# The second layer norm of a graph-and-experts kernel: other row sums, squares on ScalarE, and a tile normalised behind the next tile's sums

## The diff under test

The mean now comes from a sum that the addition of x accumulates as it goes (`accum_out`), scaled to the negative mean by a small VectorE operation. ScalarE squares the tile with that negative mean as bias, accumulates the row's sum, and takes the square root with 1/768 as scale and epsilon as bias. The squares are written over the aggregate of that tile, which is no longer needed. VectorE's program is changed in order: sums of tile t, then the normalisation of tile t - 1, then the search for the largest logits of tile t - 4 (before: of t - 3). The statistics have two buffers. The weights of expert 3, loaded over the aggregate, wait for the last square root. TensorE's and GpSimd's programs are as before, but for the constant epsilon. The hunks that only rename semaphores are left out.

```diff
--- before.py
+++ after.py
@@ -213,6 +213,11 @@
         ones_b = sb("ones_b", [P, P], BF16)
         before = sb("before", [P, P], BF16)
         zeros = sb("zeros", [P, 1])
+        eps = sb("eps", [P, 1])
+        s1 = sb("s1", [P, 2])
+        nmean = sb("nmean", [P, 2])
+        sq = sb("sq", [P, 2])
+        sd2 = sb("sd2", [P, 2])
         iota_p = sb("iota_p", [P, P], F16)
         iota_c = sb("iota_c", [P, 1])
         iota_x = sb("iota_x", [P, NX])
@@ -422,7 +427,7 @@
                 sp.dma_start(h2_dram[t * P:(t + 1) * P, :], xg[t % 2]).then_inc(h2_out[t % 2], 16)
             sp.wait_ge(res_done, NT)
             load_expert(2, 2)
-            sp.wait_ge(x1_ready, NT)
+            sp.wait_ge(sd2_ready, NT)
             load_expert(3, 3)
             with sp.Fori(1, NX // WSLOTS) as q:
                 for s in range(WSLOTS):
@@ -475,6 +480,7 @@
             ch.link(g.iota(iota_c[:, :], pattern=[[0, 1]], base=0, channel_multiplier=1,
                            allow_small_or_imprecise_dtypes=True))
             ch.link(g.memset(zeros[:, :], 0.0))
+            ch.link(g.memset(eps[:, :], LN_EPS))
             ch.link(g.memset(limit[0:1, 0:1], MAX_RANGE))
             ch.link(g.memset(limit[0:1, 1:2], P - 0.5))
             ch.link(g.memset(limit[0:1, 2:3], 0.5))
@@ -870,7 +876,7 @@
             v.reciprocal(rden[:, :, :], rden[:, :, :]).then_inc(rden_ready, 1)
 
 
-            def x1_norm(t):
+            def x1_sum(t):
                 dve.wait_ge(scaled, t + 1)
                 dve.wait_ge(res_done, t + 1)
                 for i in range(2):
@@ -879,14 +885,26 @@
                                     ALU.add).then_inc(summed, 1)
                 dve.wait_ge(summed, 2 * t + 2)
                 bt = base[:, t].rearrange("p (h e) -> p h e", e=D)
-                v.scalar_tensor_tensor(bt, agg4[:, t, :, 0:D], 0.0, bt, ALU.max, ALU.add).then_inc(x1_ready, 1)
+                v.scalar_tensor_tensor(bt, agg4[:, t, :, 0:D], 0.0, bt, ALU.max, ALU.add,
+                                       accum_out=s1[:, t % 2:t % 2 + 1]).then_inc(x1_ready, 1)
                 dve.wait_ge(x1_ready, t + 1)
                 if t >= 2:
 
+                    dve.wait_ge(h2_ready, t - 1)
+                v.tensor_scalar(nmean[:, t % 2:t % 2 + 1], s1[:, t % 2:t % 2 + 1], -1.0 / F, None, ALU.mult)\
+                    .then_inc(mean2_ready, 1)
+
+            def norm2(t):
+                dve.wait_ge(h2_ready, t)
+                dve.wait_ge(sd2_ready, t + 1)
+                link(v.reciprocal(rstd[:, :], sd2[:, t % 2:t % 2 + 1]))
+                if t >= 2:
+
                     dve.wait_ge(h2_turned, t - 1)
                     dve.wait_ge(h2_out[t % 2], t // 2 * 16)
-                norm(t, base[:, t], xg[t % 2].rearrange("p (c q) -> p q c", c=C6), var2_ready, sd2_ready, h2_ready,
-                     (lambda: largest(t - 3)) if t >= 3 else None)
+                v.tensor_scalar(xg[t % 2].rearrange("p (c q) -> p q c", c=C6),
+                                base[:, t].rearrange("p (q c) -> p q c", c=C6),
+                                nmean[:, t % 2:t % 2 + 1], rstd[:, 0:1], ALU.add, ALU.mult).then_inc(h2_ready, 1)
 
             def largest(t):
 
@@ -896,7 +914,13 @@
                 v.max_index(ix8[:, t, :], mx8[:, t, :], lg[:, t, :]).then_inc(maxed_index, 1)
 
             for t in range(NT):
-                x1_norm(t)
+                x1_sum(t)
+                if t:
+                    norm2(t - 1)
+                if t >= 4:
+                    largest(t - 4)
+            norm2(NT - 1)
+            largest(NT - 4)
 
 
 
@@ -1203,7 +1227,15 @@
                         a.activation(e_row, e_row, ACT.Exp).then_inc(wide_step, 1)
 
 
-            deviation(0, var2_ready, sd2_ready)
+            def deviation2(t):
+                act.wait_ge(mean2_ready, t + 1)
+                a.activation(agg4[:, t, :, 0:D], base[:, t].rearrange("p (h e) -> p h e", e=D), ACT.Square,
+                             bias=nmean[:, t % 2:t % 2 + 1], accum_out=sq[:, t % 2:t % 2 + 1]).then_inc(sq_ready, 1)
+                act.wait_ge(sq_ready, t + 1)
+                a.activation(sd2[:, t % 2:t % 2 + 1], sq[:, t % 2:t % 2 + 1], ACT.Sqrt, bias=eps[:, 0:1],
+                             scale=1.0 / F).then_inc(sd2_ready, 1)
+
+            deviation2(0)
 
             def logits(t):
                 act.wait_ge(logits_done, t + 1)
@@ -1211,7 +1243,7 @@
 
             for t in range(NT):
                 if t + 1 < NT:
-                    deviation(t + 1, var2_ready, sd2_ready)
+                    deviation2(t + 1)
                 act.wait_ge(h2_turned, t + 1)
                 for i in range(2):
                     a.activation(xgT[t % 2][:, 3 * i:3 * i + 3, :],
```

More of the change, by code:

```diff
@@ L291, in gnn_moe_kernel @@
          w_ready, mult_done, edge_done, agg_added, wide_iota, wide_step, attention_done, small_turned,
-         smallT_ready, rden_ready, res_done, scaled, summed, x1_ready, var2_ready, sd2_ready, h2_ready,
+         smallT_ready, rden_ready, res_done, scaled, summed, x1_ready, mean2_ready, sq_ready, sd2_ready, h2_ready,
          h2_turned, h2T_ready, logits_done, logits_read, maxed, maxed_index, ex_in,
@@ L304, in gnn_moe_kernel @@
              "w_ready mult_done edge_done agg_added wide_iota wide_step attention_done small_turned "
-             "smallT_ready rden_ready res_done scaled summed x1_ready var2_ready sd2_ready h2_ready "
+             "smallT_ready rden_ready res_done scaled summed x1_ready mean2_ready sq_ready sd2_ready h2_ready "
              "h2_turned h2T_ready logits_done logits_read maxed maxed_index ex_in "
```

## The program it belongs to

```python
h = layernorm(x)                                    # x: 1250 x 768
x = x + relu(res(h) + agg(h))                       # attention over 20000 edges, 12 heads of 64
h2 = layernorm(x)                                   # (x - mean) / sqrt(var + 1e-5): the norm that is changed
x = x + experts(h2)                                 # 32 experts, top 2 by softmax(h2 @ gate_w.T), four layers each
```

## Baseline

| | before |
|---|---|
| median of 3 runs | 673.14 us (672.75 to 673.24) |
| profiled execution, its own time | 672.7 us |
| its span | 670.9 us |
| first sum of a tile (L878) in the chain of waits | 309.73, 314.80, 319.86 us |
| granted clock, 309.70 to 314.80 us | 1.00 |
| granted clock, 314.80 to 319.80 us | 0.66 |
| TensorE busy in these two stretches | 3.60, 5.00 us |
| VectorE busy in these two stretches | 4.86, 4.75 us |
| ScalarE busy in these two stretches | 1.05, 1.05 us |

### One profiled run, no edit

One profiled execution on the slowest core, in us unless ns is written; L12 is line 12 of the kernel. 1 busy time (PEld: TensorE's weight loads), 2 busy tenths in 40 slices (PEclk: granted clock), 3 DMA queues, 4 the chain that ended last, 5 costly groups with the idle time before them and its releaser, 6 DMA issues.

```text
span 670.9 us, 9874 instructions
## 1 busy us (share of the span) xinstructions
PE 587.4 (88%) x3115; PEld 439.4 (65%) x3115; DVE 396.1 (59%) x848; ACT 214.5 (32%) x569; POOL 267.3 (40%) x352
## 2 busy tenths in 40 slices
PE   1873899999999999878856799999999999999891
PEld 0862455555555555468745588888888888888650
DVE  3796699798988999889957222222222222222277
ACT  1564334743443333102220233333333333333200
POOL 2304777777776775091010313332222333321100
PEclk9995899999999999968855599999999999999955
DMA  8864989998988997041170249999999999995088
GB/s 254 320 240 152 313 311 315 383 359 309 311 304 289 316 309 268 0 173 71 71 266 33 78 165 340 313 343 321 327 331 314 324 334 328 322 329 216 36 348 345
DMA packets 58872, 175.77 MB, mean 262 GB/s; under 512 B 10271, under 2 KB 27063, under 8 KB 58323
## 3 DMA queue, kind: packets, MB, share of 16 engines
q1 hardware_dynamic: 38995, 95.90, 40.5%
q0 software_dynamic: 17680, 79.05, 33.2%
q10 hardware_dynamic: 2160, 0.37, 0.3%
HBM read 160.64 MB, written 24.45 MB: 276 GB/s over the span
## 4 chain that ended last, share of the span: by engine, by line
PE 75%; DVE 14%; issue 4%; POOL 3%; DMA 2%; ACT 1%; ACTq 1%; DVEq 0%; POOLq 0%
PE bank L1378 29%; PE bank L1508 13%; PE bank L1541 13%; PE bank L1515 9%; PE duo L1305 4%; PE bank L1486 3%; DVE bns L600 3%; POOL ring L513 2%; DVE aggw L878 1%; DVE xs L882 1%; PE bank L1473 1%; PE bank L1454 1%; DMA ring<-edge_rows,si 1%; DVE aggw L622 1%; DVE xs L1081 1%
## 5 line engine op out<-in xcount | busy, mean ns | idle before, releaser
L1378 PE MATMUL bank<-ring,ohr 128*128 128x390 f32 x628 | 210.1, 496 | 5.4 <-DVE ring L745 5.4
L513 POOL DMA_INDIRECT ring<-edge_rows,si x157 | 157.1, 1000 | 80.2 <-issue 42.6
L1378 PEld LDWEIGHTS bank<-ring,ohr 128*128 128x128 f32 x628 | 119.7, 192 | 91.2 <-issue 8.3
L745 DVE TENSOR_TENSOR ring<-ring,duo 128x780 f32<-128x780 f32 x157 | 146.9, 956 | 1.2 <-ACT duo L1157 1.2
L551 POOL DMA_INDIRECT y<-ring,so x32 | 32.7, 1023 | 160.3 <-DVE ring L990 147.8
L983 DVE TENSOR_SCALAR ring<-bank,bT 128x128 f32<-128x128 f32 x64 | 22.4, 350 | 109.2 <-PE bank L1515 106.3
L990 DVE TENSOR_SCALAR ring<-bank,slot_v 128x384 f32<-128x384 f32 x32 | 19.8, 618 | 74.9 <-PE bank L1541 74.9
L1305 PE MATMUL duo<-ident,ring 128*128 128x128 f32 x312 | 49.8, 303 | 9.9 <-DVE ring L609 6.8
L1146 ACT ACTIVATE ohr<-iota_p,ndm 128x128 f32<-128x128 f16 x157 | 49.6, 387 | 6.5 <-DVE flags L710 6.5
L1305 PEld LDWEIGHTS duo<-ident,ring 128*128 128x128 f32 x312 | 41.6, 162 | 12.6 <-DVE ring L609 7.9
L1508 PE MATMUL bank<-ring,aggw 128*128 128x128 f32 x384 | 48.1, 284 | 0.9 <-DVE ring L975 0.9
(11 more groups left out here) (200 smaller groups left out, 770.0 us busy)
## 6 DMA issues: line engine op xcount, KB each, us to landing
aggw<-in_L_ffn_W SPq DMA_DIRECT2D x16, 768.0 KB, 4.7
aggw<-in_L_ffn_Wl SPq DMA_DIRECT2D x16, 768.0 KB, 9.9
aggw<-in_L_ffn_W SPq DMA_DIRECT2D x32, 256.0 KB, 6.1
ring<-y SPq DMA_DIRECT2D x9, 768.0 KB, 10.8
ring<-in_L_ffn_W SPq DMA_DIRECT2D x8, 768.0 KB, 4.8
ring<-in_L_ffn_Wl SPq DMA_DIRECT2D x8, 768.0 KB, 9.7
hres<-in_L_ffn_W SPq DMA_DIRECT2D x8, 768.0 KB, 4.7
hres<-in_L_ffn_Wl SPq DMA_DIRECT2D x8, 768.0 KB, 9.9
```

The costliest lines, as they stand in the source:

```text
L513: g.indirect_dma_start(ring[:, j % SLOTS * FX:(j % SLOTS + 1) * FX], None, h_dram, bass.IndirectOffsetOnAxis(si[:, j:j + 1], 0), bounds_ch ...
L745: v.tensor_tensor(G[:, k, :, 1:DX], G[:, k, :, 1:DX], w.unsqueeze(2).broadcast_to([P, H, D1]), ALU.mult).then_inc(mult_done, 1)
L1378: ins = T.matmul(pair(g, i), ohr[:, j % SLOTS, :], G[:, j % SLOTS, i * HH:(i + 1) * HH, 1:DX], start=(j == GROUPS[g]), stop=(j == GROUPS[g ...
```

## Timing with the edit

Run time went up by 2.5%.

The changed kernel takes 689.65 us (687.91 to 690.66, four runs) against 672.94 us before: a ratio of 1.0248, with a 95% interval of 1.0222 to 1.0274. It is slower by 16.7 us. The profiled execution took 690.66 us, with a span of 688.9 us; the profiled executions thus differ by 18.0 us, a little more than the medians.

A forecast was written before the change was run, and what follows sets the result against it. A serial loop of VectorE and TensorE was taken to bound the changed stage: eight rounds add 15 us, the last normalisations give back some 3, so 673.1 + 12.4 = 685.5 us, range 677 to 693.

The forecast's parts named there:

- VectorE sets the pace before: Stage between edge work and experts: VectorE repeats every 5.07 us per tile, almost without idle; TensorE and ScalarE have slack.
- some 10 us: Saving over ten tiles by busy time alone, with VectorE needing about 3.8 us per tile.
- ScalarE has room for the square: Same stage: ScalarE gets a square of 768 columns, roughly 1 us, beside its 1.05 us per tile.
- The loop becomes serial: VectorE's sums through normalisation, 3.8 us, then TensorE's turn plus product, 2.19 or 4.08 us: rounds of 6.0 or 7.9 us.
- A mixture of the two: TensorE's clock partly full, partly half: about 7 us per round instead of 5.07; eight rounds add 15 us.
- The last two normalisations: End of the stage: they stand close together and give back some 3 us.
- Sum: Whole kernel: 673.1 + 12.4 = 685.5 us.
- The other side: TensorE finishes the product of t+2 before normalisation of t ends; VectorE saves 1.2 us per tile, about 664 us; faster 0.06.

## Review

### Why the prediction was right, and where a size was off

The main cause: the change puts the normalisation of a tile directly in front of the sums that read a product which TensorE, in its unchanged program, makes only behind the turn of that same normalised tile. VectorE and TensorE then work in turns. VectorE's wait for that product, in front of its half sums, went from 0.2 to 31.0 us in all, and the kernel from 672.94 to 689.65 us. The proof is the changed kernel with one edit more, in TensorE's order: each product is issued one tile earlier, still behind a turn. The wait is gone and the kernel takes 658.87 us, 0.979 of the time before. The old operations with the new order alone took 705.05 us (a single run); the new operations with the old order alone took 671.93 us, against 672.48 before. So it's the order, not the accumulator or ScalarE's part.

Point by point:

- **VectorE sets the pace before, at 5.07 us per tile, and the change takes about 1.2 us of work from it.** Right. With the product issued earlier, a tile took 3.69 us; the prediction had put VectorE's own need at about 3.8 us. Its "some 10 us" for ten tiles was low even by its own terms, 1.2 us times ten; the kernel with the product issued earlier gained 13.7 us.
- **ScalarE has room for the square, roughly 1 us.** Right: the square took 0.94 us, its read-out 0.19 and the root 0.29; ScalarE was busy for 2.29 us of a round of 7.3 to 7.7. The root was 0.20 us before, without a bias read from a column. The Trainium skill, ScalarE: Activation LUTs, What ACT_TABLE_LOAD costs, states about 280 ns plus 0.833 ns per column for an activation with such a bias, and about 93 ns for each such operand; an estimate by that page is 0.92 us for the square, and the trace's 0.94 and the root's growth from 0.20 to 0.29 us agree.
- **The loop becomes serial: 3.8 us on VectorE, then 2.19 us for turn and product at full clock or 4.08 at half clock, so 6.0 or 7.9 us per round.** Right in the mechanism; the sizes were a little too high. VectorE's part was 3.5 us, and a round at half clock throughout took 7.67 and 7.72 us. For the loop at full clock the rows give an estimate of 5.8 us: with products of no use added on TensorE its clock stayed full, turn and product took 2.15 us and the round 6.01 us, of which 0.25 us was the turn standing behind the added products.
- **A mixture of the two, about 7 us in each of eight rounds, 15 us in all.** Too low; this is the main mis-sized term. From the first sums of tile 1 to those of tile 9 the eight rounds took 7.78 us on average (289.81 to 352.03 us), against 5.26 before (293.00 to 335.06), which is 20.2 us more. One of them took 9.04 us, with GpSimd's scaling beside it and longer operations on VectorE; the last six took 7.54 on average. The mixture was there in the granted clock, 0.50 to 0.77 in the last seven, but where part of a round was at full clock it fell mostly on the logits and not on turn and product, which are the part in the chain. Those took 3.7 to 4.1 us in these seven rounds.
- **The last two normalisations stand close together and give back some 3 us.** Wrong; the second mis-sized term. They did come close together, but nothing was gained there. The end of the stage is TensorE's, before and after: from the logits of tile 8 to those of tile 9, with turn and copy between, it took 5.06 us in both kernels. In the new order tile 8 is normalised only behind the sums of tile 9, so its logits begin 6.02 us after the first of these sums (352.03 to 358.05) and not 4.71 (335.06 to 339.77). That costs 1.3 us. What came back came at the beginning: no normalisation stands between the sums of tile 0 and of tile 1 any more, and they lie 2.34 us apart instead of 5.60, which gives 3.3 us.
- **Sum.** 20.2 + 1.3 - 3.3 is 18.2 us, within 0.1 us of the shift of 18.28 seen in the profiled execution; the medians lie 16.7 us apart. Forecast were 12.4 us, and 685.5 us against 689.65.
- **The other side: the product is done in time and the kernel takes about 664 us.** It didn't happen here, but the mechanism is real. It needs the product's place in TensorE's program to move too, and then brings more: 658.87 us.

On the clock: in the changed kernel TensorE stood idle for 1.2 to 3.7 us of each of the last seven rounds, and the granted clock over a round was 0.50 to 0.77, a mixture of its two levels, 1.2 and 2.4 GHz. With the waits filled by useless products it was 1.00 from 306.3 us on, and the kernel with that added work was 13.3 us shorter (676.40 us); with the product one tile earlier, TensorE idled 0.21 us per tile and had 1.00 as well. The Trainium skill, TensorE: Matmul & The Clock Gate, Part 1, says that the clock follows how busy the array has lately been, with 1.2 and 2.4 GHz as the two states; the two traces with filled waits agree. The busy share of a stretch does not tell its clock by itself, as the same work takes longer at half clock: TensorE was busy for 6.50 of 7.67 us at 0.50 in the changed kernel, and for 3.60 of 5.10 us at 1.00 in the kernel before. In the kernel before, with VectorE on the critical path, half clock cost next to nothing from 309.73 us on (a round of 5.06 us at a clock of 0.66, of 5.07 at 1.00). The change put turn and product on the path, and there the clock has a price: rounds of 7.54 us on average, where 5.8 is the estimate at full clock.

One trial stays a warning. With the product of tile t+2 issued ahead of the turn of tile t, instead of that of t+3 behind it, the changed kernel took 676.76 us, not the 666 expected of it: TensorE then had nothing to do while ScalarE copied the turned tile, idled 0.96 us per tile, and the next product stood behind that wait and the logits. VectorE's wait fell only from 31.0 to 19.7 us.

### What to carry to other kernels

When you delay a step by one tile on one engine, go through the other engines' programs and ask what is issued behind that step's result; here the product for two tiles later had to become the product for three tiles later, or the two engines took turns. Test the two halves of such a change apart: here the order alone cost 32.6 us, the operations alone nothing, and the two together, with TensorE's order adjusted, gained 13.7 us. And price a new chain through TensorE near half clock if each round of it begins behind a wait of TensorE, even where the stretch's mean clock is higher: behind waits of 1.2 to 3.7 us turn and product took 3.7 to 4.1 us here, against 2.15 at full clock.

### What had not been expected of the hardware

- The sum with x takes 0.96 us for 768 columns with the accumulator as without (a median of 0.958 us in both kernels), both inputs float32 in SBUF; the read-out is a separate 0.08 us. The Trainium skill, Vector Engine (DVE) Microarchitecture Reference, Points that are easy to get wrong, warns that this shape of instruction has half the throughput with two SBUF inputs that are not bfloat16. No trace here shows that: the normalisation, which reads one tensor of as many columns, took no less, 1.08 to 1.12 us once GpSimd was done, and no run has the sum with an input of another type. What is shown is that the accumulator adds nothing but its read-out.
- The square ran ahead of the table load for the root: in the changed kernel the first square starts at 289.92 us under the table left from the attention, and the load of 1.28 us comes behind it, in front of the first root. Before, the same load had passed unseen in ScalarE's idle time. It delayed the first normalised tile by about 0.6 us (VectorE's idle time before the reciprocal at 292.65 us), and no later one, as none of the following squares and roots needed a load.
- While GpSimd scaled the aggregates, single VectorE operations took longer: the sum with x of tile 2 took 1.57 us and the normalisation beside it 1.84, against 0.96 and 1.08 to 1.12 once GpSimd was done at about 304 us. That GpSimd is the cause is argued from the timing alone; no run tests it.
